# Folding a router into the down projection and re-ordering three queues of a mixer kernel

## The chip, the core and the metric

The kernel runs on one core of a Trainium2 chip. The metric is the device time of one launch in microseconds. Five engines work from queues of their own, each in its written order: TensorE (PE, with its weight loads as PEld), VectorE (DVE), ScalarE (ACT), GpSimd (POOL) and SyncE (SP, which issues DMAs). They wait for each other by semaphores alone; nothing re-orders the work at run time.

## The reference

Token ids `x` (8 sequences of 2048) pick rows of a table of 1250 x 128. One layer follows: a normalised mixer with a residual, then a normalised mixture of experts with a residual.

```python
h = pe[x]                                        # 8 x 2048 x 128
h = h + mixer(layernorm(h))                      # mLSTM, chunkwise
h = h + experts(layernorm(h))

# mixer: x_up = x @ W_up.T, split in x_mlstm and x_og (256 each)
#   x_mlstm = silu(causal conv of 4 taps + bias); q, k, v and two gates by matmul
#   8 heads of 32: scores times a decay matrix in a chunk, a state carried between chunks
#   h = num / den; h = (h + skip * x_mlstm) * silu(x_og); return h @ W_down.T
# experts, for every token:
logits = xf @ Wr.T + br                          # 8 experts
probs = softmax(logits); top2_prob, top2_idx = top_k(probs, 2)
y = sum over the two: top2_prob * (gelu(xf @ W1[e] + b1[e]) @ W2[e] + b2[e])
```

Layernorm has no weights: (x - mean) / sqrt(var + 1e-5). All is float32.

## The kernel before

**Tables first.** Since the first layer sees only the 1250 table rows, the normalisation and `W_up` are applied once to the table (lines 593 to 615): `table_x` holds the half that goes into the convolution, `table_po` holds the plain row (128) and silu of the output gate (256). Mixer steps gather rows of both by token id (`gather_x`, `gather_po`).

**Mixer steps.** The sequences are cut into 16 chunks of 128 tokens and two groups of four sequences, 32 steps. A step `st` is written out on each engine as a function `slot(st)`; work of the neighbours is mixed in: `nx` is the next step, `pv`, `pp` and `ppp` the one, two and three steps back. On TensorE: turn the gathered rows, project q and k, turn h of `pv`, project v and gates of `nx`, scores, project `pv` down, scores, then `attend` for four sequences. On VectorE: convolution of `nx` (`convolve`), output gate of `pv`, `weigh_k`, gate biases, the routing of a past step, `weigh_scores` for eight heads, `gate_rows` for `nx` (its last instruction writes `row_stab`), then `sum_heads` 0 to 3 and `normalise`, which begins with the instruction that writes `den` and ends with the one that writes `h_tm`.

**The loop around `decay`.** `row_stab` of the next step is stored to DRAM and read back into all 128 partitions (`stabilisers`, SP, lines 478 to 485); GpSimd sets the half above the diagonal (`mask`, line 1626); ScalarE takes exponentials head by head (`exp_weights`, line 1481), which VectorE multiplies into the scores (line 1018).

**Routing.** After the residual add (`add_residual`, line 1000) a step's rows are measured (`row_moments`), GpSimd takes the inverse root (`scale_rows`), VectorE the bias (`normalise_rows`), ScalarE writes xn (`scale_xn`, line 1496). TensorE then turns xn (`turn_xn`), ScalarE keeps it (`keep_xn`), TensorE multiplies it by the router (`route`), and VectorE keeps the logits in the middle of head sum 3 (`keep_logits`). One step later come `find_top`, `choose`, TensorE's `rank`, `place_rows` and `place_tokens`; a step after that GpSimd scatters the rows to their slots (`scatter_rows`).

**Schedule.** Tokens are routed in four batches. Once a batch's totals are known, `schedule` works out in four parts which expert each tile belongs to; a part a step, called by `parts` in the middle of head sum 3 (lines 1261 to 1265).

**Expert tiles.** 160 tiles of 256 rows follow, each a turn, two matmuls to the hidden layer, gelu, four matmuls back. The routing of the last three steps is laid among the first tiles, at written tile numbers. GpSimd gathers the experts' rows back (`fetch`, line 1670) once a batch's tiles are stored; VectorE adds them to h1.

**What sets the order around the change.** ScalarE's `slot` has `scale_xn(pp)` between the exponentials of heads 4, 5 and those of heads 6, 7, ahead of `log_gates(nx)`. `silu_x` (line 1455) writes `xm`, which has two buffers, and waits until `gate_output` of the step that shares the buffer has read it (`skip_mixed`, written with y_s, line 969).

Of the kernel before, what the change touches and what calls it, by code (L numbers as in the profile page):

```python
# [81 lines left out]
def build(nc, x, pe, w_up, w_q, w_k, w_v, w_ig, b_ig, w_fg, b_fg, conv_w, conv_b, skip, w_down, w_r, b_r, w1, b1, w2, b2, out):  # L82
# [15 lines left out]
    PO = D + INNER  # L98
# [3 lines left out]
    NE, _, FH = w1.shape  # L102
    FK = FH // P
# [30 lines left out]
    with ExitStack() as ctx:  # L134
# [13 lines left out]
        wr = sb("wr", [P, NE])  # L148
        brb = sb("brb", [P, NE])
# [19 lines left out]
        h1_sb = [sb(f"h1_sb{g}", [P, G, D]) for g in range(2)]  # L169
# [7 lines left out]
        xnT = sb("xnT", [P, GT])  # L177
# [51 lines left out]
        with ExitStack() as mixer_ctx:  # L229
# [11 lines left out]
            wd = mix("wd", [P, KT, D])  # L241
# [12 lines left out]
            xm = [mix(f"xm{g}", [P, KT, GT]) for g in range(2)]  # L254
# [38 lines left out]
        weights_in = sem("weights_in")  # L293
        pe_in = sem("pe_in")
# [102 lines left out]
        xn_T = sem("xn_T")  # L397
        xn_T_kept = sem("xn_T_kept")
        logits_out = sem("logits_out")
# [14 lines left out]
        WEIGHTS_IN = 16 * (7 + 2 * KT + 2 * G + 2)  # L414
# [13 lines left out]
        PEELED = 24  # L428
# [25 lines left out]
        def _(sp):  # L454
            sp.dma_start(pe_sb[:, :, :], pe.rearrange("(t p) d -> p t d", p=VR)).then_inc(pe_in, 16)
            sp.dma_start(wup[:, :], w_up).then_inc(wup_in, 16)
            sp.dma_start(ids_i[:, :], x.rearrange("b (c t) -> (b c) t", t=L)).then_inc(ids_in, 16)
            for dst, src in ((wq, w_q), (wk, w_k), (wd, w_down)):
                sp.dma_start(dst[:, :, :], src.rearrange("(k p) n -> p k n", p=P)).then_inc(weights_in, 16)
# [9 lines left out]
            sp.dma_start(wr[:, :], w_r).then_inc(weights_in, 16)  # L469
# [5 lines left out]
            sp.wait_ge(tpe_kept, 1)  # L475
            sp.dma_start(table_po.rearrange("(t p) n -> p t n", p=VR), tpo_sb[:, :, :]).then_inc(table_po_out, 16)
# [10 lines left out]
            def store_h1(st):  # L487
                wait(sp, h1_summed, 1, st, 1)
                dst = h1[st.g * G:(st.g + 1) * G, bass.ds(st.c * L, L), :]
                sp.dma_start(dst.rearrange("b t d -> t b d"), h1_sb[st.g][:, :, :]).then_inc(h1_stored[st.g], 16)  # L490
# [103 lines left out]
        def _(pe_):  # L594
# [3 lines left out]
            for t in range(VT + 1):  # L598
# [5 lines left out]
                if t == 0:  # L604
                    pe_.wait_ge(wup_in, 16)
                    continue
# [4 lines left out]
                T.matmul(bank[2 + (t - 1) % 2][0:VR, :], emb_nT[:, (t - 1) % 2, :], wup[:, :], start=True, stop=True).then_inc(up_done, 1)  # L611

            pe_.wait_ge(ids_float, 1)
# [3 lines left out]
            def turn_x(st):  # L617

                wait_dma(pe_, x_rows_in, st, G)
                for k in range(KT):  # L620
                    if k == 0:
                        wait(pe_, state_kept, G, st.before, 3)
                    else:
                        wait(pe_, row_steps, 5, st.prev, 1)
                        if st.prev.exists and st.prev.prev.exists and st.prev.prev.prev.exists:
# [107 lines left out]
            def attend(st, b, between=None):  # L733
# [32 lines left out]
                if between is not None:  # L766
                    between()
# [939 lines left out]
```

## Time and profile before

| | |
|---|---|
| median of three runs | 1758.69 us (1757.79 to 1760.94) |
| profiled execution, its own time | 1758.59 us |
| its span, first to last instruction | 1756.7 us |
| busy: TensorE, weight loads | 1464.5 us, 1223.4 us |
| busy: VectorE, ScalarE, GpSimd | 1336.9 us, 856.1 us, 927.1 us |
| mean granted TensorE clock | 0.935 of full speed |

Busy time counts instructions on the engine's data path, not its waits or its issuing of DMAs. In the rows further down a line such as L1018 is the line of the kernel, `out<-in` are the program's names, and square brackets tell how long the engine had been idle and what released it.

### The profile page before, as it was taken

What the parts mean: (1) busy time and instruction counts of PE and PEld (TensorE: products, weight loads), DVE (VectorE), ACT (ScalarE), POOL (GpSimd) and SP (SyncE); (2) the same over time, 40 slices, a digit from 0 to 9 for tenths busy, and PEclk for the clock granted to TensorE, in tenths of its full rate; (3) what the DMA queues carried; (4) which work ended last, traced back from release to release, by engine and by line L of the source; (5) the groups of instructions that cost most, each with busy time, mean ns of one, the idle gap of its engine ahead of it and who ended that gap; (6) DMA issues with size and microseconds to landing.
All of it is one profiled execution on the core that took longest, in us unless ns stands there. A gap on an engine that the chain in (4) does not pass through costs nothing. (4 is left out here: it accounts for less than half of the span.)

```text
span 1756.7 us, 34371 instructions
## 1 busy us (share of the span) xinstructions
PE 1464.5 (83%) x10695; PEld 1223.4 (70%) x10695; DVE 1336.9 (76%) x4332; ACT 856.1 (49%) x2191; POOL 927.1 (53%) x883
## 2 busy tenths in 40 slices
PE   3489899999898899988888998988888899999800
PEld 1267787777776777777666777777777799999700
DVE  5268888888888888888888888888875667777622
ACT  1266655666655556665555565655533444444300
POOL 0243345655544555555444555554462237777776
PEclk8689999999999999999999999999989999999955
DMA  2432233223333323333343333333423457778742
GB/s 80 157 118 92 91 127 116 102 103 113 118 115 121 129 97 103 108 118 108 112 124 120 104 102 103 114 118 122 144 61 106 148 173 236 238 235 242 210 117 82
DMA packets 155800, 225.14 MB, mean 128 GB/s; under 512 B 24255, under 2 KB 132837, under 8 KB 151525
## 3 DMA queue, kind: packets, MB, share of 16 engines
q1 hardware_dynamic: 101669, 125.90, 21.2%
q0 software_dynamic: 30912, 76.07, 15.0%
q10 hardware_dynamic: 23040, 20.98, 3.6%
q8 instruction: 88, 1.44, 0.3%
q14 instruction: 91, 0.75, 0.1%
HBM read 160.29 MB, written 62.58 MB: 127 GB/s over the span
## 5 line engine op out<-in xcount | busy, mean ns | idle before, releaser
L1626 POOL TENSOR_SCALAR_AFFINE_SELECT decay<-decay 128x2048 f32<-128x2048 f32 x64 | 126.9, 2001 | 463.0 <-DMA decay<-stab_dram 463.0
L1638 POOL DMA_INDIRECT slot_in<-xn,slot_i x256 | 268.5, 1049 | 121.9 <-issue 74.0
L1481 ACT ACTIVATE decay<-decay,cols 128x128 f32<-128x128 f32 x1024 | 308.6, 387 | 38.0 <-POOL decay L1626 38.0
L1670 POOL DMA_INDIRECT expert_rows<-slot_out,out_slots x256 | 244.7, 956 | 119.6 <-issue 76.8
L738 PE MATMUL bank<-v,decay 128*128 128x132 f32 x2048 | 288.8, 289 | 15.4 <-DVE decay L1018 15.4
L738 PEld LDWEIGHTS bank<-v,decay 128*128 128x128 f32 x2048 | 261.9, 199 | 20.9 <-DVE decay L1018 18.8
L1559 ACT ACTIVATE hidden<-bank,w_now 128x256 f32<-128x256 f32 x320 | 134.6, 471 | 193.3 <-PE bank L866 147.5
L1018 DVE TENSOR_TENSOR decay<-bank,decay 128x512 f32<-128x512 f32 x256 | 165.0, 685 | 52.3 <-ACT decay L1481 50.3
L866 PE MATMUL bank<-tile_xT,w_now 128*128 128x256 f32 x640 | 168.2, 386 | 6.2 <-DVE tile_xT L1310 5.4
L873 PE MATMUL bank<-w_all,hidden 128*128 x1280 | 170.9, 277 | 2.1 <-ACT hidden L1559 2.1
L1609 POOL DMA_INDIRECT x_rows<-table_x,ids_T x132 | 125.6, 951 | 71.4 <-issue 39.9
L873 PEld LDWEIGHTS bank<-w_all,hidden 128*128 128x128 f32 x1280 | 156.8, 193 | 2.9 <-issue 2.8
L686 PE MATMUL bank<-wvg,xm 128*128 128x272 f32 x512 | 130.9, 410 | 21.1 <-ACT xm L1455 19.2
L1609 POOL DMA_INDIRECT po_rows<-table_po,ids_T x128 | 125.7, 982 | 38.5 <-issue 38.5
L644 PE MATMUL bank<-xm,wq 128*128 128x512 f32 x256 | 126.1, 638 | 20.4 <-DVE osum L1057 20.4
L962 DVE SCALAR_TENSOR_TENSOR conv<-bank,taps,conv 128x512 f32<-128x512 f32 x192 | 129.4, 744 | 1.1
L686 PEld LDWEIGHTS bank<-wvg,xm 128*128 128x128 f32 x512 | 92.6, 193 | 53.4 <-ACT xm L1455 28.6
L866 PEld LDWEIGHTS bank<-tile_xT,w_now 128*128 128x128 f32 x640 | 110.3, 193 | 16.7 <-DVE tile_xT L1310 7.3
L1310 DVE COPY tile_xT<-bank 128x256 f32<-128x256 f32 x160 | 67.9, 424 | 67.7 <-PE bank L857 64.4
L711 PE MATMUL bank<-qT,kT 32*128 32x128 f32 x2048 | 115.8, 286 | 2.9 <-DVE decay L1018 2.3
L1066 DVE TENSOR_TENSOR state<-bank,state_d 32x66 f32<-32x66 f32 x512 | 112.9, 220 | 5.2
L644 PE MATMUL bank<-xm,wk 128*128 128x512 f32 x256 | 115.1, 592 | 0.0
(178 smaller groups left out, 2676.0 us busy)
## 6 DMA issues: line engine op xcount, KB each, us to landing
decay<-stab_dram SPq DMA_DIRECT2D x32, 2048.0 KB, 7.2
tile_rows<-slot_in SPq DMA_DIRECT2D x160, 128.0 KB
slot_out<-tile_out ACTq DMA_DIRECT2D x160, 128.0 KB
h<-h_sb SPq DMA_DIRECT2D x32, 256.0 KB, 2.5
h_again<-h SPq DMA_DIRECT2D x32, 256.0 KB, 3.7
out<-out_rows SPq DMA_DIRECT2D x32, 256.0 KB
slot_in<-zero_rows SPq DMA_DIRECT2D x33, 128.0 KB, 2.7
slot_in<-xn,slot_i POOLq DMA_INDIRECT x256, 2.2
```

Of the source, the lines that this page charges most:

```text
L644: last = T.matmul(SC[at + m][:, :], w[:, k, m * P:(m + 1) * P], xm[st.g][:, k, :], start=k == 0, stop=k == KT - 1)
L686: last = T.matmul(OX[b % 2][:, 0:INNER + 2 * NH], xm[st.g][:, k, b * L:(b + 1) * L], wvg[:, k, :], start=k == 0, stop=k == KT - 1)
L738: last = T.matmul(o[:, k * HPK * E1:(k + 1) * HPK * E1], decay[st.g][:, b * NH + k * HPK + r, 0:L], v1[st.g][:, b, k, r, :, :].rearrange(" ...
L866: T.matmul(bank[1 + t.g + 2 * k][:, 0:TR], w1_now[t.n % AHEAD][:, k * P:(k + 1) * P], tile_xT[t.g][:, :], start=True, stop=True).then_inc( ...
L873: last = T.matmul(bank[6 + t.g][:, r * P:(r + 1) * P], hidden[t.g][:, k, r * P:(r + 1) * P], w2_all[:, bass.ds(e, 1), k * D:(k + 1) * D].r ...
L962: V.scalar_tensor_tensor(at, PJ[k][:, :].rearrange("p (b t) -> p b t", b=G), taps[:, k, TAPS - 1 - by:TAPS - by], at, ALU.mult, ALU.add).t ...
L1018: V.tensor_tensor(e, SC[r][:, :].rearrange("p (b t) -> p b t", b=G), e, ALU.mult).then_inc(sd_ready, 1)
L1481: last = A.activation(e, e, ACT.Exp, bias=cols[st.g][:, 0, b * NH + h:b * NH + h + 1])
L1559: A.activation(hidden[t.g][:, k, :], bank[1 + t.g + 2 * k][:, 0:TR], ACT.Gelu, bias=w1_now[t.n % AHEAD][:, FH + k:FH + k + 1]).then_inc(ge ...
L1609: Q.indirect_dma_start(out=rows[st.g][:, b, :], out_offset=None, in_=table[:, :], in_offset=bass.IndirectOffsetOnAxis(ap=ids_T[:, st.c, at ...
L1638: Q.indirect_dma_start(out=slot_in[:, :], out_offset=bass.IndirectOffsetOnAxis(ap=slot_i[st.g][:, j:j + 1], axis=0), in_=xn[st.g][:, j % G ...
L1670: Q.indirect_dma_start(out=expert_rows[st.n % AHEAD][:, j, :], out_offset=None, in_=slot_out[0:rows, :], in_offset=bass.IndirectOffsetOnAx ...
```

## The change

The router is folded. Layernorm takes the mean off and scales: logits = rstd * (h1 - mean) @ Wr + br = rstd * (h1 @ Wc) + br, where Wc is Wr with each column's mean taken off. h1 is the table row plus y @ W_down, so eight columns are added to both: `W_down @ Wc` beside `wd`, and `pe @ Wc` beside the table row. `wd` is now 136 columns wide (`DE`), and so are h1 and the first part of `table_po`. TensorE's `turn_xn` and `route`, ScalarE's `keep_xn` and the buffer `xnT` are gone; VectorE scales eight columns of h1 by rstd and adds the bias. As 4 x 136 columns do not fit a bank, the fourth sequence of the down projection goes to another (`OX[1]`), with new waits. The routing that came three steps behind (`ppp`) now comes two behind (`pp`), and two steps instead of three are routed among the tiles, at earlier tile numbers.

The schedule parts are called between head sums 0 and 1, a step earlier; `scale_xn` stands at the end of ScalarE's `slot`; `xm` has three buffers. Cut to the core:

```diff
@@ weights and tables, ahead of the first step
+                    T.matmul(bank[5][:, 0:NE], ones_pp[:, :], wr[:, :], start=True, stop=True).then_inc(router_summed, 1)
+                T.matmul(bank[4][0:VR, (t - 1) * NE:t * NE], emb_nT[:, (t - 1) % 2, :], wr_centred[:, :], start=True, stop=True)
+            V.scalar_tensor_tensor(wr_centred[:, :], bank[5][:, 0:NE], -1.0 / D, wr[:, :], ALU.mult, ALU.add).then_inc(router_centred, 1)
+            V.tensor_tensor(tpo_sb[:, :, D:DE], bank[4][0:VR, 0:VT * NE].rearrange("p (t e) -> p t e", e=NE),
+                            spread[:, :].unsqueeze(2).broadcast_to([VR, VT, NE]), ALU.mult).then_inc(trouter_kept, 1)
+            V.tensor_copy(wd[:, :, D:DE], bank[5][:, 0:KT * NE].rearrange("p (k e) -> p k e", k=KT)).then_inc(down_router_kept, 1)
...
@@ TensorE, project_down
+                    if st.n < NSTEP - 2:
+                        wait(pe_, gates_biased, G, st.next.next, G)
+                        wait(pe_, v_kept, G, st.next.next, G)
...
+                    to = PJ[0][:, b * DE:(b + 1) * DE] if b < G - 1 else OX[1][:, 0:DE]
-                        last = T.matmul(PJ[0][:, b * D:(b + 1) * D], y[:, k, b * L:(b + 1) * L], wd[:, k, :], start=k == 0, stop=k == KT - 1)
+                        last = T.matmul(to, y[:, k, b * L:(b + 1) * L], wd[:, k, :], start=k == 0, stop=k == KT - 1)
@@ TensorE, attend: the wait for h1_summed of st.prev moves ahead of the state's matmuls
@@ TensorE, slot
-                if pp.exists:
-                    turn_xn(pp, None if is_last(st) else nx)
-                attend(st, 3, lambda: route(pp) if pp.exists else None)
+                attend(st, 3)
@@ VectorE, add_residual
+                V.tensor_tensor(h1_sb[st.g][:, 0:G - 1, :], PJ[0][:, 0:(G - 1) * DE].rearrange("p (b d) -> p b d", b=G - 1), po_rows[st.g][:, 0:G - 1, 0:DE], ALU.add)
+                V.tensor_tensor(h1_sb[st.g][:, G - 1, :], OX[1][:, 0:DE], po_rows[st.g][:, G - 1, 0:DE], ALU.add).then_inc(h1_summed, 1)
@@ VectorE, keep_logits
-                wait(dve, logits_out, 1, st, 1)
+                wait(dve, ln_scaled, 1, st, 1)
+                V.tensor_tensor(logits[:, :, :], h1_sb[st.g][:, :, D:DE], ln_rstd[:, :].unsqueeze(2).broadcast_to([P, G, NE]), ALU.mult).then_inc(logits_scaled, 1)
+                wait(dve, logits_scaled, 1, st, 1)
+                V.tensor_tensor(logits[:, :, :], logits[:, :, :], brb[:, :].unsqueeze(1).broadcast_to([P, G, NE]), ALU.add).then_inc(top_steps, 1)
@@ VectorE, slot
-                if ppp.exists:
-                    find_top(ppp)
+                if pp.exists:
+                    keep_logits(pp)
+                    find_top(pp)
...
+                    place_tokens(pp)
+                    probabilities(pp)
+                parts(st)
                 sum_heads(st, 1)
...
-                sum_heads(st, 3, between)
+                sum_heads(st, 3)
@@ VectorE, among the tiles: place_rows of the last step but one at tile 1, row_moments(LAST) 2, place_tokens 3,
@@ keep_logits and find_top(LAST) 4, choose 5, place_rows 7, place_tokens 8, schedule 9 to 12; PEELED = 16 for 24
@@ ScalarE, silu_x
-                    wait(act, skip_mixed, KT, st.before, k + 1)
+                    wait(act, skip_mixed, KT, st.before.prev, k + 1)
@@ ScalarE, slot
-                if pp.exists:
-                    scale_xn(pp)
                 if not is_last(st):
                     log_gates(nx)
-                if ppp.exists:
-                    exp_top(ppp)
+                if pp.exists:
+                    exp_top(pp)
                 exp_weights(st, range(LATE, NH))
                 if not is_last(st):
                     exp_rows(nx)
-                if pp.exists:
-                    keep_xn(pp)
+                if pp.exists:
+                    scale_xn(pp)
```

## Rows read from the trace of the kernel before

**Rows 1.** Answers for one line each: durations in ns (min/median/max), first and last start

```profile
L1081 DVE TENSOR_TENSOR h_tm<-osum,den x32: 1224/1225/1226, 123.3 to 1313.9; 128x1024 f32<-128x1024 f32 x32
...
L1072 DVE SCALAR_TENSOR_TENSOR den<-osum x32: 214/560/1982, 120.7 to 1312.8; 128x32 f32<-128x32 f32 x32
```

**Rows 2.** Waits by pair, VectorE, whole span: total us, times, longest

```profile
DVE decay L1018 <- ACT decay L1481: 50.3, 65, 1.8
...
DVE osum L1057 <- PE bank L738: 18.5, 22, 1.6
```

**Rows 3.** VectorE in order of time, one step: start us, us, instruction, [idle before]

```profile
780.34 0.17 DVE L981 TENSOR_TENSOR gates<-bank,gbias 128x16 f32<-128x16 f32 x1 [0.15 <-ACT v L1462]
...
783.12 0.17 DVE L981 TENSOR_TENSOR gates<-bank,gbias 128x16 f32<-128x16 f32 x1 [0.45 <-ACT v L1462]
...
791.26 0.69 DVE L1018 TENSOR_TENSOR decay<-bank,decay 128x512 f32<-128x512 f32 x1 [1.16 <-ACT decay L1481]
...
792.43 0.69 DVE L1018 TENSOR_TENSOR decay<-bank,decay 128x512 f32<-128x512 f32 x1 [0.47 <-ACT decay L1481]
```

**Rows 4.** ScalarE in order of time, the same step

```profile
777.22 1.38 ACT L1455 ACTIVATE xm<-conv,convb 128x512 f32<-128x512 f32 x2 [1.34 <-DVE y_s L969]
...
788.17 1.63 ACT L1496 ACTIVATE xn<-h_sb,ln_bias,ln_rstd 128x128 f32<-128x128 f32 x4
...
789.97 2.43 ACT L1481 ACTIVATE decay<-decay,cols 128x128 f32<-128x128 f32 x8
```

**Rows 5.** All engines in order of time, from row_stab to `den` of another step

```profile
1030.36 0.95 POOL L1609 DMA_INDIRECT x_rows<-table_x,ids_T  x1 [0.30 <-issue]
...
1033.79 0.27 DVE L1034 TENSOR_TENSOR row_stab<-row_b,row_m 32x128 f32<-32x128 f32 x1
...
1042.94 3.97 POOL L1626 TENSOR_SCALAR_AFFINE_SELECT decay<-decay 128x2048 f32<-128x2048 f32 x2 [11.63 <-DMA decay<-stab_dram]
...
1046.27 0.71 DVE L1072 SCALAR_TENSOR_TENSOR den<-osum 128x32 f32<-128x32 f32 x1
```

**Rows 6.** Groups of VectorE by line: count, busy us, mean ns, idle before

```profile
L1177 DVE TENSOR_SCALAR tiles_i<-total_up 128x8 int32<-128x8 int32 x4 | 5.8, 1440 | 0.1
...
L1189 DVE TENSOR_TENSOR row_by<-shift 128x7 f32<-128x7 f32 x4 | 2.4, 596 | 0.1
```

**Rows 7.** One schedule instruction, in a step and among the tiles

```profile
614.70 1.95 DVE L1193 TENSOR_TENSOR past_by<-past,row_by 128x8 f32<-128x8 f32 x1
...
1381.08 0.16 DVE L1193 TENSOR_TENSOR past_by<-past,row_by 128x8 f32<-128x8 f32 x1
```

**Rows 8.** TensorE's first projection in order of time; last, a stretch: busy, clock, DMA

```profile
846.78 5.37 PE L644 MATMUL bank<-xm,wq 128*128 128x512 f32 x8 [2.11 <-DVE osum L1057]
...
889.22 6.50 PE L644 MATMUL bank<-xm,wq 128*128 128x512 f32 x8 [3.23 <-DVE osum L1057]
...
1008.23 3.65 PE L644 MATMUL bank<-xm,wq 128*128 128x512 f32 x8
...
889.20:895.00 5.80, 5.78 (x7) 2.51 (x8) 5.48 (x14) 2.32 (x7) 4.38 (x6) 0.51 0.10 34
```

**Rows 9.** Answer for the line of the last gathers: ns, first and last start

```profile
L1670 POOL DMA_INDIRECT expert_rows<-slot_out,out_slots x256: 942/945/1092, 1427.0 to 1749.2; - x128
```

**Rows 10.** TensorE in order of time, among the first tiles

```profile
1337.76 0.63 PE L776 MATMUL bank<-ident,xn 128*128 128x128 f32 x4 [0.49 <-ACT xn L1496]
...
1342.18 0.96 PE L784 MATMUL bank<-wr,xnT 128*128 128x8 f32 x8
...
1357.18 0.63 PE L776 MATMUL bank<-ident,xn 128*128 128x128 f32 x4 [0.86 <-ACT xn L1496]
```

**Rows 11.** More groups of VectorE by line

```profile
L1000 DVE TENSOR_TENSOR h_sb<-bank,po_rows 128x512 f32<-128x512 f32 x32 | 22.1, 690 | 0.8 <-PE bank L697 0.8
...
L1116 DVE TENSOR_TENSOR below_top<-top_v 128x32 f32<-128x32 f32 x32 | 5.5, 173 | 0.0
...
L1072 DVE SCALAR_TENSOR_TENSOR den<-osum 128x32 f32<-128x32 f32 x32 | 22.9, 714 | 1.0
```

More of the change, by code:

```diff
@@ L168, in build @@
         ident = sb("ident", [P, P])
-        h1_sb = [sb(f"h1_sb{g}", [P, G, D]) for g in range(2)]
+        h1_sb = [sb(f"h1_sb{g}", [P, G, DE]) for g in range(2)]
         ln_stats = sb("ln_stats", [P, G, 6])
@@ L253, in build @@
             conv = [mix(f"conv{g}", [P, KT, G, L + TAPS - 1]) for g in range(2)]
-            xm = [mix(f"xm{g}", [P, KT, GT]) for g in range(2)]
+            xm = [mix(f"xm{g}", [P, KT, GT]) for g in range(3)]
             qT = mix("qT", [P, KT, GT])
@@ L610, in _ @@
                     pe_.wait_ge(tog_kept, t - 2)
+                T.matmul(bank[4][0:VR, (t - 1) * NE:t * NE], emb_nT[:, (t - 1) % 2, :], wr_centred[:, :], start=True, stop=True)
                 T.matmul(bank[2 + (t - 1) % 2][0:VR, :], emb_nT[:, (t - 1) % 2, :], wup[:, :], start=True, stop=True).then_inc(up_done, 1)
+            for k in range(KT):
+                last = T.transpose(bank[6][:, k * P:(k + 1) * P], wd[:, k, 0:D], ident[:, :])
+            last.then_inc(down_T, 1)
+            pe_.wait_ge(down_T_kept, 1)
+            for k in range(KT):
+                last = T.matmul(bank[5][:, k * NE:(k + 1) * NE], wd_T[:, k, :], wr_centred[:, :], start=True, stop=True)
+            last.then_inc(down_router, 1)
             pe_.wait_ge(ids_float, 1)
@@ L624, in turn_x @@
                         wait(pe_, row_steps, 5, st.prev, 1)
-                        if st.prev.exists and st.prev.prev.exists and st.prev.prev.prev.exists:
-                            wait(pe_, top_steps, 4, st.prev.prev.prev.prev, 1)
                     for b in range(G):
@@ L750, in attend @@
                 wait(pe_, state_kept, G, st.before, b + 1)
+                if b == 0:
+                    wait(pe_, h1_summed, 1, st.prev, 1)
                 for k in range(KT):
@@ L765, in attend @@
                     wait(pe_, sd_ready, NH, st, NH)
[L766 to L767 removed]
                 own(1).then_inc(heads_out, 1)
[L770 to L785 removed]
             def rank(st):
                 wait(pe_, onehot_ready, 1, st, 1)
[L790 to L791 removed]
+                if st.n < NSTEP - 2:
+                    wait(pe_, k_tm_kept, 2, st.next.next, 2)
                 T.matmul(PJ[1][:, 0:G * NE], earlier[:, :], chosen[:, :, :].rearrange("p b e -> p (b e)"), start=True, stop=False)
@@ L1213, in parts @@
                 for b in range(NB - 1):
-                    part = st.n - 2 * CUTS[b + 1] - 3
+                    part = st.n - 2 * CUTS[b + 1] - 2
                     if 0 <= part < 4:
```

217 lines of the change are left out of this document (84 added, 133 removed).

## The prediction

> **What bounds the kernel now.** I read the page's busy line first: no engine is full over the whole span, so each stage has to be read by itself. There are two: 32 mixer steps, then 160 expert tiles.
>
> The mixer's period comes from one instruction that runs once in a step, the one that writes h_tm: first at 123.3, last at 1313.9, 31 periods of 38.4 us [rows 1]. Next I went through one step in order of time, engine by engine. VectorE works almost without a gap and waits in three places. It waits for ScalarE's exponentials of heads 6 and 7, 1.16 and 0.47 us [rows 3], in total 50.3 us in 65 waits, two in each step [rows 2]. The cause stands in ScalarE's queue: the four instructions that scale xn, 1.63 us, sit ahead of these exponentials [rows 4]. It waits before the gates, 0.15 us at the first and 0.45 at the last of four in the step shown, since ScalarE's activated input (xm) came 1.34 us late, behind VectorE's y_s [rows 3, 4]. And the last head sum waits for TensorE, 18.5 us in 22 waits [rows 2], behind the router's matmuls.
>
> A second loop runs beside it: row_stab, its copy through DRAM into `decay`, GpSimd's mask, then VectorE's `den`. In the step shown row_stab ends at 1034.06 and the mask at 1046.91, 12.85 us later, and `den`, 0.21 us alone, begins at 1046.27 and ends at 1046.98, with the mask [rows 5]. Over all steps it takes 0.21 to 1.98 us, 0.56 at the median [rows 1]. So between row_stab and `den` a faster VectorE gains nothing; the step gets shorter by what is saved between `den` and the next row_stab, and by what holds `den` beyond the mask's end.
>
> In the expert stage GpSimd sets the end: 256 gathers from 1427.0 to 1749.2 [rows 9], 1.26 us from one to the next. They can begin once tile 39 is stored; the whole stage moves with that.
>
> **The change part by part.** The sum is made against the profiled execution, 1758.59 us (span 1756.7), which lies 0.1 us under the median of 1758.69.
>
> *Scaling moved behind ScalarE's step.* Without the 1.63 us ahead of them, log_gates and the last two exponentials come 1.6 us earlier. VectorE's two waits (1.63 us) go. They stand between `den` and row_stab, so this counts in full. What is late next is head 7 itself, by some 0.15 us. The scaling goes into the time after exp_rows, where ScalarE waited until TensorE had turned xn; the scatter that reads xn is issued a step later, behind the mask. Cost there: nothing. If that cover were gone, 1.63 us a step would come back.
>
> *Third buffer.* xm no longer waits for y_s, so the 1.34 us goes [rows 4]; gates 0, though, then follow VectorE's own k_tm directly and win only their 0.15, and the third gate product, which needs their bank, the same. I take 0.15 us.
>
> *Folded router inside a step.* On TensorE the turning of xn (0.63) and the routing (0.96) go, by the same instructions in the expert stage [rows 10]; both stood between row_stab and `den`, where the mask is last: nothing, but `den` is then reached earlier and waits longer. project_down gets 136 columns for 128: four matmuls of 128 columns take 0.63 [rows 10], its sixteen about 2.5, so between nothing and 8/128 of that, 0.16, beside VectorE's work. On VectorE the residual add becomes two, of 408 and 136 columns: from 0.69 [rows 11] to about 0.8, so +0.1. The logits become two small instructions, each near the 0.17 of below_top [rows 11], placed ahead of find_top; +0.4 with the gap between them, of which the 0.45 before the last gates [rows 3] covers all. Uncovered it would be 12 us in all. TensorE's new waits in project_down are for gates and v, which VectorE and ScalarE finish before it gets there; behind it queue rank and the second score half. So per step 1.63 + 0.15 - 0.1, taken as 1.6, in the 29 steps that scale: **46 us**.
>
> *Schedule parts.* Three batches of four parts lie in the mixer, 12 steps. Of a batch's 18 instructions, eight groups of four, from L1177 at 5.8 us to L1189 at 2.4 (30.3 together), average near 1 us [rows 6], though one of them takes 0.16 in the expert stage and 1.95 in a step [rows 7]. Less the fourth batch, at 0.17 each, and their own 0.17, that is 24.8 us of being held, as `den` is, by the mask, plus 18 x 0.16 x 3 = 8.6 of work. Of these 33 us some 0.8 in each of 12 steps only filled the wait for TensorE before the last sum (18.5/22, [rows 2]), 9.7; and 0.8 in each would have been spent in `den` anyway (32 at the group's mean of 0.71 [rows 11], less 0.21, over the 20 steps without parts). 33.4 - 9.7 - 9.7 = **14 us**. Between sums 0 and 1 GpSimd waits for the copy, so the parts run at 0.16 each, at most 0.9 us a step, under `den`'s wait.
>
> At this place a rule is to be weighed. The Trainium skill, page "SBUF — State Buffer", section "Who interferes with whom", says that a VectorE instruction with two SBUF inputs contends with a GpSimd instruction that reads SBUF, and the one that comes second waits for the whole of the other. The held parts, and `den` after they have moved, agree. It also speaks against the new logits, both with two SBUF inputs, as GpSimd issues gathers and scatters there that read their indices from SBUF. The rows say otherwise: below_top, of two SBUF inputs and at that very place, keeps a mean of 0.17 [rows 11]. By the rows the logits cost nothing; by the rule they are the last rival below.
>
> *TensorE's clock.* After steps with parts the first projection ran at a granted clock near 0.5, the lower of the two levels, 1.2 GHz: 5.37 us where 3.65 is usual, and 6.50 once [rows 8]. There were four such steps, three of the milder kind; before each TensorE had waited over 2 us for the last head sum [rows 8]. Without these waits I take back 3 x 1.72 + 2.85 = 8 us and, since a shorter wait of about 1 us now stands there in every step (the routing is gone), I give 2 of it back: **6 us**.
>
> *Expert stage.* Two steps are routed in it and not three. On TensorE's path go two turnings with the wait for xn (0.49 + 0.63 and 0.86 + 0.63) and two routings of 0.96 [rows 10]: 4.5 us, and one rank, two small products put at 0.5. All of it lies ahead of tile 39: **5 us**. The last mixer step gains the routing's 0.96 at its last sum and loses 0.4 to the logits: 0.5.
>
> *Ahead of the first step.* Ten small matmuls join a loop that TensorE bounds; four of that size took 0.96 [rows 10], so 10 x 0.24 = 2.4, and 0.3 for the centred weights: **-2.7**. The folded weights follow beside the table's store.
>
> Sum: 46 + 14 + 6 + 5 + 0.5 - 2.7 = 69, so 1758.6 - 69 = **1690 us**.
>
> **The rivals.**
> *The copy gets later.* GpSimd's last gather ends at 1031.31, 2.75 us before row_stab's end [rows 5]; the change brings row_stab 1.6 us closer to it. If the gathers' landing then delays the copy by as much, the first term goes: 1690 + 46 = 1736. For: `den`'s spread shows masks late by up to 1.77 us [rows 1]. Against: the gathers are all issued by then. 7%.
> *More is gained.* The gates' waits go too, 0.5 us a step: 29 x 0.5 = 15, 1675. For: xm has 1.3 us of lead. Against: the gates share two banks with the products. 15%.
> *The clock falls in every step (the slower one).* Place: the first projection, after TensorE's new idle time in front of it. At 6.50 for 3.65 us it is 2.85 a step, 29 x 2.85 = 83, and the 6 are not won: 1690 + 89 = 1779. It decides from 69/29 = 2.4 us a step. For: four steps did it [rows 8]. Against: they had waited over 2 us, and here it is about 1. 3% for that, and 5% for the 1.72 of the milder case, 1690 + 50 + 6 = 1746.
> *The scaling was not the cause.* If log_gates waits for the sigmoid, not the scaling, heads 6 and 7 stay late: same 1736. Against: these exponentials begin 0.17 us after the scaling's end [rows 4]. 2%.
> *The logits wait for GpSimd.* Two waits of up to one gather (0.95, [rows 5]) less 0.45 of cover: 1.45 x 29 = 42, 1732. By the page's rule this would be so; the row is against it [rows 11]. 3%.
>
> **How the numbers follow.** The forecast has 65%, its own range 1674 to 1706. The range of 1660 to 1720 takes in the case of more gain and leaves out the others, 20 in 100. A repeat of this kernel can tell 0.2%, 3.5 us, from no change. Faster 0.95, same 0.02, slower 0.03.
>
> **What would show it.** Right: the wait of VectorE for ScalarE's exponentials falls from 50.3 us to under 10; xm waits for conv, not y_s; no schedule instruction in a step over 0.3 us, and `den` near 1.5 in every step; h_tm's period near 36.3; first gather near 1358. Wrong: a period over 37.5; logits over 0.3 us; L644's first projections over 5 us in many steps; a copy that takes the mask's end beyond 14 us after row_stab.

## The result, and the profile after

The changed kernel takes **1675.96 us** at the median of four runs (1673.73 to 1680.98), the kernel before 1759.41 (1757.79 to 1760.94) beside it: a ratio of **0.953**, with a 95% interval of 0.9506 to 0.9554. The profiled execution took 1676.81 us (span 1674.9), 81.8 less than that of before; 69 had been forecast, 1690 us with a range of 1660 to 1720.

First the waits by pair, VectorE and then ScalarE, whole span (total us, times, longest):

```profile
DVE gates L978 <- ACT v L1448: 32.4, 45, 3.4
...
DVE osum L1055 <- PE bank L760: 4.0, 4, 1.3
...
DVE decay L1016 <- ACT decay L1467: 2.7, 8, 0.6
```

```profile
ACT decay L1467 <- POOL decay L1598: 58.5, 32, 12.8
...
ACT xm L1441 <- DVE conv L959: 3.8, 1, 3.8
```

VectorE's wait for the last exponentials fell from 50.3 us to 2.7, its wait for TensorE before the last head sum from 18.5 to 4.0 [rows 2], and xm no longer waits for y_s [rows 4]. Then the lines of h_tm, `den` and the last gathers (ns min/median/max, first and last start), and groups of VectorE by line (count, busy us, mean ns, idle before):

```profile
L1079 DVE TENSOR_TENSOR h_tm<-osum,den x32: 1224/1225/1226, 123.4 to 1234.7; 128x1024 f32<-128x1024 f32 x32
...
L1070 DVE SCALAR_TENSOR_TENSOR den<-osum x32: 213/1210/2077, 121.6 to 1233.7; 128x32 f32<-128x32 f32 x32
...
L1639 POOL DMA_INDIRECT expert_rows<-slot_out,out_slots x256: 948/955/1070, 1342.1 to 1667.3; - x128
```

```profile
L1103 DVE TENSOR_TENSOR logits<-logits,brb 128x32 f32<-128x32 f32 x32 | 6.2, 193 | 1.1
L1101 DVE TENSOR_TENSOR logits<-h_sb,ln_rstd 128x32 f32<-128x32 f32 x32 | 5.8, 181 | 0.0
...
L1177 DVE TENSOR_SCALAR tiles_i<-total_up 128x8 int32<-128x8 int32 x4 | 0.9, 232 | 0.1
```

Against [rows 1, 6, 9]: h_tm's period is (1234.7 - 123.4) / 31 = 35.8 us, before 38.4; `den`, 0.21 us by itself, now takes 1.21 at the median, before 0.56, since VectorE comes to it earlier by more than the mask does; the schedule instruction of 1440 ns takes 232; the first gather starts at 1342.1, before at 1427.0. The new logits take 0.18 and 0.19 us.

Last, one step, all engines in order of time (start us, us, instruction, idle before):

```profile
587.82 2.00 POOL L1598 TENSOR_SCALAR_AFFINE_SELECT decay<-decay 128x2048 f32<-128x2048 f32 x1
588.72 1.16 DVE L1070 SCALAR_TENSOR_TENSOR den<-osum 128x32 f32<-128x32 f32 x1
...
590.75 1.22 DVE L1079 TENSOR_TENSOR h_tm<-osum,den 128x1024 f32<-128x1024 f32 x1
591.04 1.85 POOL L1610 DMA_INDIRECT slot_in<-xn,slot_i  x1 [0.20 <-issue]
...
610.98 0.95 POOL L1581 DMA_INDIRECT x_rows<-table_x,ids_T  x1 [0.30 <-issue]
612.63 0.27 DVE L1032 TENSOR_TENSOR row_stab<-row_b,row_m 32x128 f32<-32x128 f32 x1
...
621.57 3.97 POOL L1598 TENSOR_SCALAR_AFFINE_SELECT decay<-decay 128x2048 f32<-128x2048 f32 x2 [9.64 <-DMA decay<-stab_dram]
624.24 1.37 DVE L1070 SCALAR_TENSOR_TENSOR den<-osum 128x32 f32<-128x32 f32 x1
```

Three distances in such rows carry the rest of this document. **A** is from `den`'s end to row_stab's end: 612.90 - 589.88 = 23.0 us. **P** is from row_stab's end to `den`'s start: 11.3. **M** is from row_stab's end to the mask's end: 12.6. `den` waits where P is shorter than M; then the step is about A + M. The last gather ends 0.97 us ahead of row_stab's end.

The mask is two instructions of 2.0 us each. In five of the 29 steps measured below it comes so late (M there from 13.4 to 15.5 us) that `den` is held little or not at all (0.21 to 0.41 us) and the instruction behind it is, for 1.9 to 2.0 us where it takes 0.19; in the last of the five the next one is held too (1.92 for 0.18). Such a hold, 1.7 us or more, counts in A. One such step of the changed kernel:

```profile
260.97 3.97 POOL L1598 TENSOR_SCALAR_AFFINE_SELECT decay<-decay 128x2048 f32<-128x2048 f32 x2 [10.46 <-DMA decay<-stab_dram]
262.79 0.25 DVE L1070 SCALAR_TENSOR_TENSOR den<-osum 128x32 f32<-128x32 f32 x1
263.07 1.91 DVE L1072 TENSOR_TENSOR den<-den,cols 128x32 f32<-128x32 f32 x1
```

### The profile page after: what moved, and what is told of

The parts are those of the page before. It is cut to its first block and busy times, and to the rows that moved or that the text cites. A ratio compares the mean times of both kernels' runs of the same rounds, so it can differ in the third digit from the quotient of the medians.

```text
span 1674.9 us, 33576 instructions
## 1 busy us (share of the span) xinstructions
PE 1407.2 (84%) x10339; PEld 1168.6 (70%) x10339; DVE 1341.7 (80%) x4400; ACT 833.8 (50%) x2159; POOL 934.2 (56%) x883
## 5 line engine op out<-in xcount | busy, mean ns | idle before, releaser
L1610 POOL DMA_INDIRECT slot_in<-xn,slot_i x256 | 273.8, 1069 | 77.7 <-issue 74.3
L760 PE MATMUL bank<-v,decay 128*128 128x132 f32 x2048 | 272.2, 281 | 12.3 <-DVE decay L1016 11.9
L760 PEld LDWEIGHTS bank<-v,decay 128*128 128x128 f32 x2048 | 248.2, 191 | 21.0 <-DVE decay L1016 17.6
L1425 ACT ACTIVATE conv<-bank,taps 128x512 f32<-128x512 f32 x64 | 40.8, 686 | 261.8 <-PE bank L649 261.7
L1581 POOL DMA_INDIRECT po_rows<-table_po,ids_T x128 | 125.0, 977 | 38.6 <-issue 38.4
L663 PE MATMUL bank<-xm,wq 128*128 128x512 f32 x256 | 120.1, 612 | 3.5 <-DVE osum L1055 3.5
L734 PEld LDWEIGHTS bank<-qT,kT 32*128 32x128 f32 x2048 | 105.9, 187 | 16.2 <-issue 11.9
```

The lines of the kernel that those rows point to most:

```text
L734: one = T.matmul(SC[r][:, b * L:(b + 1) * L], kT[rows, k, b * L:(b + 1) * L], qT[rows, k, b * L:(b + 1) * L], start=True, stop=True)
L760: last = T.matmul(o[:, k * HPK * E1:(k + 1) * HPK * E1], decay[st.g][:, b * NH + k * HPK + r, 0:L], v1[st.g][:, b, k, r, :, :].rearrange(" ...
L1581: Q.indirect_dma_start(out=rows[st.g][:, b, :], out_offset=None, in_=table[:, :], in_offset=bass.IndirectOffsetOnAxis(ap=ids_T[:, st.c, at ...
L1610: Q.indirect_dma_start(out=slot_in[:, :], out_offset=bass.IndirectOffsetOnAxis(ap=slot_i[st.g][:, j:j + 1], axis=0), in_=xn[st.g][:, j % G ...
```

## The experiments

Each kernel was timed in turn with the kernel before on one chip, where the latter took 1759 to 1767 us at the median; so ratios are compared, and 0.01 is 17.6 us. A, P and M are medians and the step a mean over 29 steps, from the third on (steps 2 to 30, counted from 0), each worked out from the starts and ends of `den`, row_stab, the mask and h_tm in the kernel's trace.

| kernel | ratio, 95% interval | A | P | M | step |
|---|---|---|---|---|---|
| before | 1 | 24.61 | 12.20 | 13.21 | 38.66 |
| changed | 0.953, 0.9506 to 0.9554 | 23.01 | 11.41 | 12.71 | 36.08 |
| u_scale | 0.9728, 0.9697 to 0.976 | 24.34 | 11.41 | 12.92 | 37.51 |
| u_parts | 0.9699, 0.9665 to 0.9734 | 24.51 | 11.41 | 12.81 | 37.23 |
| u_xm2 | 0.956, 0.9542 to 0.9577 | 23.30 | 11.41 | 12.78 | 36.34 |
| n_scale | 0.9784, 0.9744 to 0.9823 | 23.31 | 12.20 | 13.32 | 37.37 |
| n_parts | 0.9866, 0.9833 to 0.9898 | 24.59 | 12.21 | 13.17 | 38.00 |
| n_all | 0.9608, 0.9568 to 0.9648 | 22.99 | 12.20 | 13.18 | 36.32 |
| den_psum | 0.9496, 0.9475 to 0.9516 | 24.12 | 11.41 | 13.34 | 35.98 |
| htm_psum | 0.9466, 0.9445 to 0.9487 | 24.14 | 11.42 | 13.43 | 36.06 |
| eps_psum | 0.9435, 0.9409 to 0.946 | 23.53 | 11.42 | 13.47 | 35.52 |
| split_copy | 0.9437, 0.9391 to 0.9483 | 23.22 | 11.83 | 10.86 | 35.61 |
| split_early | **0.9327**, 0.9299 to 0.9354 | 23.20 | 11.22 | 10.89 | 34.99 |

### The scaling, undone and alone

`u_scale`, from the changed kernel:

```diff
                 exp_weights(st, range(MID, LATE))
+                if pp.exists:
+                    scale_xn(pp)
...
                     exp_rows(nx)
-                if pp.exists:
-                    scale_xn(pp)
```

> The changed kernel with one edit undone: xn is scaled ahead of log_gates again. Theory (the four scaling instructions, 1.63 us, ahead of the last two heads' exponentials are what VectorE waited for): VectorE waits again for ScalarE's exponentials, about 1.6 us a step, the time from den's end to row_stab's end goes from 23.0 back to 24.6 us at the median, the time between row_stab and den stays, and 30 x 1.6 = 48 us come back: 1676 + 48 = 1724 us. Rival 1 (the gain came from the folded router, whose turning, copy and routing are gone, and the place of the scaling is of no account): 1676 to 1686. Rival 2 (the scaling is only half the cause, since ScalarE's keep_xn is gone too and it has more slack now): about 1700.

`n_scale`, from the kernel before: the same call moved from ahead of `log_gates` to behind `exp_rows`, ahead of `keep_xn`.

> The kernel before with the scaling alone moved behind the exponentials and exp_rows, the router not folded: TensorE's turning of xn, ScalarE's copy and the routing now wait for it. Theory (the folding is needed to make room for the move): the time from den to row_stab falls by the same 1.6 us to 23.0 us, but the routing stands 1.6 us later in the last head sum, which VectorE waits for; den was held 0.7 us by the mask there, so some 0.9 us of it come on top between row_stab and den: a gain of 0.7 us a step, 20 us, and about 1739 us. Rival 1 (the mask covers the later routing too): the full 46 us, 1713. Rival 2 (the scaling is not the cause): 1759.

VectorE's waits for the exponentials of `u_scale`, then of `n_scale`:

```profile
DVE decay L1016 <- ACT decay L1467: 41.7, 64, 1.2
```

```profile
DVE decay L1018 <- ACT decay L1481: 12.9, 37, 0.6
```

Undone, the move costs 0.0198, 35 us, and A 1.33 us; alone it gains 0.0216, 38 us, and A 1.30. So the scaling was the cause, at 1.3 us a step and not 1.6: alone it takes 37.4 us out of the 50.3, and 12.9 stay, as the last two heads are then late by 0.4 a step themselves. The second theory fell: P stays at 12.20 in `n_scale`. The later routing did not reach VectorE, and the move did not need the folding (its first rival, at the smaller size).

### The third buffer, undone

```diff
-            xm = [mix(f"xm{g}", [P, KT, GT]) for g in range(3)]
+            xm = [mix(f"xm{g}", [P, KT, GT]) for g in range(2)]
...
-                    wait(act, skip_mixed, KT, st.before.prev, k + 1)
+                    wait(act, skip_mixed, KT, st.before, k + 1)
```

> The changed kernel with two buffers for xm again, each filled only after VectorE's y_s of two steps before has read it. Theory (what the third buffer gains is the short wait of the first and third gates, about 0.15 us a step): xm waits for y_s again, 29 x 0.15 = 4 us, 1680 us. Rival 1 (the last gates' wait, 0.5 us a step, hangs on it too): 1676 + 15 = 1691. Rival 2 (the later xm is covered entirely): 1676.

The ratio rises by 0.003, 5 us, and the intervals overlap, so the time alone doesn't tell it from nothing. The trace does: A is 0.29 us longer, and the waits (VectorE, then ScalarE) say where.

```profile
DVE gates L978 <- ACT v L1448: 40.9, 70, 3.4
...
DVE decay L1016 <- ACT decay L1467: 9.8, 29, 0.6
```

```profile
ACT xm L1441 <- DVE y_s L966: 32.7, 30, 1.3
```

The gates' wait grows by 8.5 us and that for the last exponentials by 7.1, and this second one the forecast had not counted. By the order of the queues a late xm makes v late, then the gates, and then the whole of ScalarE's list; no run takes these links one by one. 1.30 for the scaling and 0.29 for the buffer are the 1.60 that A lost.

### The schedule parts, undone and alone

`u_parts`, from the changed kernel; `n_parts` is the reverse edit of the kernel before.

```diff
-                parts(st)
                 sum_heads(st, 1)
...
-                sum_heads(st, 3)
+                sum_heads(st, 3, lambda: parts(st))
```

> The changed kernel with one edit undone: the schedule parts stand in the last head sum again. Theory (they are held there by GpSimd's mask, and the clock falls behind the long wait): schedule instructions of 1 to 2 us return in 12 steps, the time from row_stab to den's end grows by about 1.2 us in each of them (14 us in all), and TensorE's clock falls again to half at the first projection after three or four of them (the before kernel's four steps with that lost 9 us between den and row_stab): 1676 + 14 + 9 = 1699 us. Rival 1 (the held parts cost, the clock stays up since TensorE has no routing left to wait with): 1690. Rival 2 (den waits for the mask anyway by 1.1 us a step, so parts in that time cost almost nothing): 1676 to 1680.

> The kernel before with the schedule parts alone moved between head sums 0 and 1. Theory: no schedule instruction over 0.3 us in a step, 14 us less between row_stab and den in the 12 steps with parts, and no first projection at half clock behind them, 9 us more: 1759 - 23 = 1736 us. Rival 1 (the clock falls still, as it follows the wait for the routing and not the parts): 1745. Rival 2 (what the parts filled was only the wait for TensorE before the last sum, which now stands open): 1755 to 1759.

VectorE and TensorE of `u_parts` in order of time, then a stretch of TensorE's projection (length, busy us of five engines, granted clock, DMA share, GB/s), then the same stretch of work in the changed kernel:

```profile
480.05 1.86 DVE L1177 TENSOR_SCALAR tiles_i<-total_up 128x8 int32<-128x8 int32 x1
...
482.81 5.37 PE L663 MATMUL bank<-xm,wq 128*128 128x512 f32 x8 [2.51 <-DVE osum L1055]
...
522.87 6.25 PE L663 MATMUL bank<-xm,wq 128*128 128x512 f32 x8 [3.56 <-DVE osum L1055]
...
523.30:528.50 5.20, 5.20 (x7) 1.89 (x7) 4.91 (x13) 1.86 (x6) 3.98 (x5) 0.54 0.12 41
```

```profile
588.00 3.67 PE L663 MATMUL bank<-xm,wq 128*128 128x512 f32 x8
...
590.20:593.80 3.60, 3.60 (x10) 1.67 (x9) 3.42 (x8) 3.50 (x11) 3.09 (x3) 1.00 0.05 18
```

Back under the mask, the parts cost 0.0169, 30 us; taken out of the kernel before, they give 0.0134, 24 us. Both have two terms. The holds: P, summed over the 29 steps, is 20 us longer in `u_parts` than in the changed kernel, and 16 shorter in `n_parts` than before. But `den` gives some of it back, as it is held 7.5 us less in `u_parts` and 4.5 more in `n_parts`: from row_stab's end to `den`'s end the parts cost 12.6 and 11.3 us. The clock: nine first projections of `u_parts`, each behind 0.8 to 3.6 us of waiting for VectorE's sum, ran near the lower level of 1.2 GHz (0.54 of full speed in the stretch shown) and took 5.08 to 6.53 us in place of 3.67, 19 us in all; the kernel before had four, 7.9 us. In these steps `n_parts` and the changed kernel have none. The changed kernel has a single one, ahead of the last step and with no parts before it:

```profile
1199.27 5.31 PE L663 MATMUL bank<-xm,wq 128*128 128x512 f32 x8 [2.17 <-DVE osum L1055]
```

So the holds and the clock both cost, and the rivals fell; but of the second rival of `u_parts`, that `den` waits for the mask anyway, some is true (7.5 of 20 us).

### What the folding itself gives

`n_all`: the kernel before with `n_scale`'s and `n_parts`' edits and the third buffer, so that the changed kernel differs from it by the folding alone.

> The kernel before with the three edits that don't fold the router: scaling behind exp_rows, schedule parts between head sums 0 and 1, a third buffer for xm. What is left to the changed kernel (ratio 0.953) is the folding. Theory (the parts of the change add up: scaling alone 0.9784, parts alone 0.9866, the buffer 0.003): ratio 0.962, so that the folding is worth some 16 us, about 12 of it in the last step and the first 40 tiles, where steps are routed. Rival 1 (the folding is worth the 3 us that the prediction's terms gave it, 5 + 0.5 - 2.7): ratio 0.955. Rival 2 (the three need the folding, as the routing keeps TensorE waiting and its clock then falls): ratio over 0.97.

0.0078 is left for the folding, 14 us (5 to 22, with the two intervals added in squares), against 2.8 in the forecast. The traces put it in two places. The tiles take 9 us less, 8 of it within the first 40: 99.9 us from the first turn of tile 0 to that of tile 40 in `n_all`, 91.8 in the changed kernel. And the 29 steps take 7 us less, which the traces explain only in part. P is 0.8 shorter, but that counts only where `den` runs past the mask's end: in `n_all` in seven steps, 1.5 us together, in the changed kernel 0.2. The mask itself ends earlier, by 4 us in all (M's mean is 13.17 in `n_all`, 13.03 in the changed kernel); over before, changed, the three kernels with an edit undone and those three built from the kernel before, this mean runs from 13.03 to 13.33, and what sets it was not found. So the steps' part of the 14 us is not shown to be the folding's work.

### Is `den` held by the mask, and by which form of instruction?

Three variants of the changed kernel read operands of the chain from `den` to h_tm from PSUM. As A counts from `den`'s end, a wait that moves behind `den` is in A here. `den_psum` takes the first two instructions; TensorE puts exp(-m) there by a product with the identity, ahead of `turn_factors`:

```diff
...
+                T.matmul(SC[3][:, 5 * GH:6 * GH], ident[:, :], cols[st.g][:, 2, :], start=True, stop=True).then_inc(floor_out, 1)
...
-                V.scalar_tensor_tensor(den[:, 0, :], dot, -1.0, dot, ALU.mult, ALU.max).then_inc(den_steps, 1)
+                V.scalar_tensor_tensor(SC[3][:, 6 * GH:7 * GH], dot, -1.0, SC[3][:, 5 * GH:6 * GH], ALU.mult, ALU.max).then_inc(den_steps, 1)
...
-                V.tensor_tensor(den[:, 1, :], den[:, 0, :], cols[st.g][:, 2, :], ALU.max).then_inc(den_steps, 1)
+                V.scalar_tensor_tensor(den[:, 1, :], dot, 1.0, SC[3][:, 6 * GH:7 * GH], ALU.mult, ALU.max).then_inc(den_steps, 1)
```

> The changed kernel, with den's first two instructions in another form: TensorE multiplies the step's column of exp(-m) by the identity into free columns of a PSUM bank, and VectorE takes max(-dot, floor) and max(dot, that) with one input from SBUF and one from PSUM, in place of two from SBUF. Theory (VectorE's instruction with two SBUF inputs is held while GpSimd's mask runs, one with an input from PSUM is not): these two take 0.2 us each and end some 0.9 us ahead of the mask, the step for epsilon and the reciprocal follow, and only h_tm, two inputs from SBUF, is held until the mask ends: den's 1.1 us go, h_tm starts 0.7 us earlier against the mask's end, 29 x 0.7 = 20 us, about 1656 us. Rival 1 (any VectorE instruction waits while GpSimd masks): these two are held as before, 1676 to 1680 us. Rival 2 (den is free, but ScalarE's exponentials, which wait for the mask's end, come late in their place): 1670 to 1676.

`htm_psum` also writes the reciprocal to PSUM, from where h_tm reads it.

> As the run before, and the reciprocal is written to PSUM, so that h_tm too has one input from SBUF and one from PSUM. Theory (nothing from den to h_tm is then held by the mask): h_tm starts 12.2 us after row_stab and not at 13.4, 1.2 us a step, 29 x 1.2 = 35 us, about 1641 us. Rival 1 (ScalarE's exponentials behind the mask's end are then the bound: they have little to spare, as in the step from 299 to 324 us of the changed kernel xm follows them without a wait): no more than the run before, 1650 to 1660. Rival 2 (any VectorE instruction is held): 1676 to 1680.

`eps_psum` also has the second of the two instructions write to PSUM, so that the sum with epsilon reads there.

> As the run with h_tm from PSUM, and the sum with epsilon reads its input from PSUM too. In that run this one instruction, SBUF to SBUF with one input, was held until the mask ended (1.69 us where it takes 0.18) and took back what den and h_tm had won. Theory (that hold was all that was left; from den to h_tm nothing waits for the mask now): h_tm starts some 12.2 us after row_stab in every step, and VectorE alone sets the step, 23.0 + 11.4 + 0.4 = 34.8 us: 29 x 1.2 = 35 us, ratio about 0.933. Rival 1 (ScalarE's chain is then the bound: from the mask's end to row_stab it needed 22.6 us in the run before, and the mask ends 12.5 us after row_stab at best): a step of 35.1 to 35.4, ratio 0.940 to 0.945. Rival 2 (GpSimd's gathers, issued behind the mask, fall beside the next copy and delay it by 1 to 1.5 us, as in the runs with den from PSUM): 35.7 or more, ratio 0.946 to 0.950.

The chain in a step of `htm_psum`, then in a step of `eps_psum`, in order of time:

```profile
908.97 3.97 POOL L1607 TENSOR_SCALAR_AFFINE_SELECT decay<-decay 128x2048 f32<-128x2048 f32 x2 [10.77 <-DMA decay<-stab_dram]
...
910.80 0.22 DVE L1079 SCALAR_TENSOR_TENSOR bank<-osum,bank 128x32 f32<-128x32 f32 x1
911.05 0.21 DVE L1081 SCALAR_TENSOR_TENSOR den<-osum,bank 128x32 f32<-128x32 f32 x1
911.29 1.69 DVE L1083 TENSOR_SCALAR den<-den 128x32 f32<-128x32 f32 x1
913.01 0.36 DVE L1085 RECIPROCAL bank<-den 128x32 f32<-128x32 f32 x1
...
913.41 1.22 DVE L1088 TENSOR_TENSOR h_tm<-osum,bank 128x1024 f32<-128x1024 f32 x1
```

```profile
293.96 3.96 POOL L1607 TENSOR_SCALAR_AFFINE_SELECT decay<-decay 128x2048 f32<-128x2048 f32 x2 [9.42 <-DMA decay<-stab_dram]
...
296.17 0.22 DVE L1079 SCALAR_TENSOR_TENSOR bank<-osum,bank 128x32 f32<-128x32 f32 x1
296.42 0.22 DVE L1081 SCALAR_TENSOR_TENSOR bank<-osum,bank 128x32 f32<-128x32 f32 x1
296.67 0.19 DVE L1083 TENSOR_SCALAR den<-bank 128x32 f32<-128x32 f32 x1
296.90 0.36 DVE L1085 RECIPROCAL bank<-den 128x32 f32<-128x32 f32 x1
...
297.30 1.22 DVE L1088 TENSOR_TENSOR h_tm<-osum,bank 128x1024 f32<-128x1024 f32 x1
```

`den` is free at once (0.22 us in the midst of the mask, against 1.21), so the hold depends on where operands lie. But my theory had left out that the sum with epsilon, one input, SBUF to SBUF, is held too: 1.69 us, to the mask's end at 912.94. With its input in PSUM it takes 0.19, and nothing from `den` to h_tm waits.

By the time alone `den_psum` can't be told from the changed kernel, as the intervals overlap; `htm_psum` and `eps_psum` are clear of it. Even so the step of `eps_psum` fell by only 0.56 us of the 1.2 hoped for. In `eps_psum`, steps 3 to 7 show the theory's 34.7 to 35.0 us, with M at 12.7 to 13.2, and steps 11 to 17 take 35.2 to 36.3, with M at 13.8 to 14.8. GpSimd and SP in such a step, in order of time, first `eps_psum`, then the changed kernel:

```profile
603.36 0.95 POOL L1590 DMA_INDIRECT x_rows<-table_x,ids_T  x1 [0.30 <-issue]
604.39 0.27 DVE L1040 TENSOR_TENSOR row_stab<-row_b,row_m 32x128 f32<-32x128 f32 x1
604.72 0.32 SPq L494 DMA_DIRECT2D stab_dram<-row_stab  x1
606.30 0.33 SPq L497 DMA_DIRECT2D decay<-stab_dram  x1
...
614.64 3.97 POOL L1607 TENSOR_SCALAR_AFFINE_SELECT decay<-decay 128x2048 f32<-128x2048 f32 x2 [10.33 <-DMA decay<-stab_dram]
```

```profile
612.96 0.32 SPq L493 DMA_DIRECT2D stab_dram<-row_stab  x1
614.36 0.33 SPq L496 DMA_DIRECT2D decay<-stab_dram  x1
```

The last gather now ends 0.35 us ahead of row_stab, not 0.97, and from the copy's issue to the mask's start it takes 8.34 us, where the changed kernel took 621.57 - 614.36 = 7.21. That looks like the forecast's rival of the later copy, come with the next gain; but the room of 0.9 us does not tell it apart. `den_psum` and `htm_psum` have a room of 0.95 and 1.26 us at the median, as much as the changed kernel (0.96), and their M is 13.3 and 13.4. GpSimd starts its sixteen issues at the mask's end, and they take 21 us; so the copy, the mask and GpSimd's list make a loop of almost VectorE's length. Nor does the room alone explain every step of `eps_psum`: in steps 5 and 6 it is 0.3 us too, and the copy takes 7.2 from its issue. Which transfers are in the copy's way was not sorted out.

How a late mask reaches row_stab, though, the trace does show. In each of steps 11 to 17 row_stab of the next step ends 21.6 us after the mask's end (in the changed kernel 22.8 to 23.5, over all steps), and M + 21.6, 35.4 to 36.4, is about the step. In the step just shown VectorE's only waits on that way are for ScalarE before the gates, 0.83 and 0.70 us; over the whole span they are longer than in the changed kernel (32.4):

```profile
DVE gates L986 <- ACT v L1457: 44.8, 65, 3.4
```

ScalarE's list starts at the mask's end. So this is the first rival, ScalarE's chain, at 21.6 us where it had been put at 22.6, and the late mask of the second rival is what feeds it.

### The mask made earlier: two versions that beat both kernels

`split_copy`, from the changed kernel: the transfer from DRAM into `decay` as two halves, each mask behind its own.

```diff
-                sp.dma_start(decay[st.g][:, :, :].rearrange("p r w -> p (r w)"), stab_dram[st.g].partition_broadcast(P)).then_inc(decay_in[st.g], 16)
+                for j, landed in enumerate((decay_in, decay_in2)):
+                    rows = slice(j * GH // 2, (j + 1) * GH // 2)
+                    sp.dma_start(decay[st.g][:, rows, :].rearrange("p r w -> p (r w)"),
+                                 stab_dram[st.g][j * GH // 2 * L:(j + 1) * GH // 2 * L].partition_broadcast(P)).then_inc(landed[st.g], 16)
...
```

> The changed kernel with the second half of row_stab's copy (DRAM to `decay`, 2 MB) issued as two transfers of half the columns, each with a semaphore of its own, so that GpSimd masks the first half while the second lands. Theory (in the changed kernel the loop of row_stab, copy and mask is as long as VectorE's, and den, ScalarE's exponentials and GpSimd's next scatters all start at the mask's end): the mask ends one half, up to 2.0 us, earlier, about 10.8 us after row_stab and not 12.7; den, 11.33 us after row_stab, is no longer held (1.1 us), and the step falls from 36.1 to about 34.6 us: 29 x 1.3 = 38 us, ratio about 0.932. Rival 1 (a half transfer takes as long to land as the whole, or the second half lands later by what the first gains): no change, 0.953. Rival 2 (the mask is earlier, but GpSimd's gathers then fall beside the copy, as in the runs with den from PSUM): half of it, about 0.943.

M fell from 12.71 to 10.86, as expected, and `den` is not held, but 16 us came and not 38. The first mask now falls on other work; VectorE's line of ln_var in `split_copy`, then in the next run:

```profile
L1097 DVE TENSOR_SCALAR ln_var<-ln_mv 128x4 f32<-128x4 f32 x32 | 17.7, 552 | 1.3
```

```profile
L1097 DVE TENSOR_SCALAR ln_var<-ln_mv 128x4 f32<-128x4 f32 x32 | 5.4, 170 | 1.1
```

`split_early` moves that work ahead of the mask:

```diff
-                sum_heads(st, 1)
-                if not is_last(st):
-                    keep_factors(nx)
                 if pv.exists:
                     row_moments(pv)
+                if not is_last(st):
+                    keep_factors(nx)
+                sum_heads(st, 1)
                 sum_heads(st, 2)
```

> The changed kernel with the copy in two halves, and row_moments and keep_factors moved ahead of head sum 1. In the run with two halves ln_var, one input from SBUF, was held for 0.48 us by the first mask, and den stood 11.8 us after row_stab where it stood 11.33 before. Theory (without that hold den is back at 11.35): 29 x 0.45 = 13 us on top of the two halves, ratio about 0.936. Rival 1 (what stood between the masks is held in another place: the copies of keep_factors wait for TensorE's turned factors or for the mask): no gain, 0.944. Rival 2 (TensorE is next: VectorE's y_s, which waited 0.4 us in most steps there for the turned h, waits longer by what den gains): 0.941 to 0.944.

ln_var is back at 0.17 us, P at 11.22, and the ratio at 0.9327: another 0.011, 19 us, more than the 13 of the hold alone. Three first projections that had slowed in `split_copy`, 4.9 us together, are at full clock in its trace. Against the changed kernel the two edits gain 0.020, some 36 us.

## Why the prediction was right, and where its terms were off

The direction held, and the cause of the largest part. That 81.8 us came where 69 had been forecast has its places in the traces: the 29 steps gave 75 where the terms for them made 66, the last step 4.1 for 0.5, and the start cost 0.1 for 2.7. The terms:

* **Scaling, buffer and residual add: 46 forecast, 46.4 measured** (A's median fell 1.60 us, times 29; added up step by step A fell 49.8, with 7.7 of the clock in it, by `n_parts`, and 6.9 of the new hold behind `den` against it). That the sum came so near is luck, as its split was not right: 1.30 for the scaling and 0.29 for the buffer, against 1.63 and 0.15. The step that missed is "what is late next is head 7 itself, by some 0.15 us": alone, heads 6 and 7 stay 0.4 us late. What takes that away is the buffer and the folding together: VectorE's wait for them is 12.9 us in `n_scale`, 10.4 with the buffer (`n_all`), 9.8 with the folding but not the buffer (`u_xm2`), and 2.7 with both.
* **Schedule parts: 14 forecast, 11 to 13 measured** (from row_stab's end to `den`'s end, `n_parts` and `u_parts`). The 14 was 23.7 off P less 9.7 that `den` would wait instead; both were too large, P fell 16 and `den` took 4.5, and the errors cancel in part. The reason was too narrow: it named instructions with two inputs from SBUF, but L1177, the longest of [rows 6], has one. Both forms are held.
* **TensorE's clock: 6 forecast, 7.9 in the projections' excess** [rows 8]. The 2 us given back for a new wait in every step were wrong in steps 2 to 30. A wait does stand in nearly every step, but ahead of the turning of the gathered rows, `PE bank L649 <- DVE state L1064: 38.0, 28, 1.6`, and no first projection behind it is slow; that for the last sum is 3.5 us over the whole of the changed kernel. Only ahead of the last step did it come, 1.6 us (the line at 1199.27).
* **Folding: 2.8 forecast (5 + 0.5 - 2.7), about 14 measured**, the largest miss. The tiles gave 7.5 to 8 and not 5 (5.7 and 8.2, counted from the last h_tm to the first gather, against the kernel before and `n_all`); the forecast had only TensorE's instructions and waits in it, and what the third routed step costs VectorE among the tiles was left out. That VectorE's share is the rest was not tried. Inside the steps "nothing" was 7 us by the traces, for the most part a mask that ends earlier, with no reason found. The 2.7 us ahead of the first step can't be seen: the first projection of q starts 0.9 us later, the first h_tm at 123.4 against 123.3, and the four kernels that begin as before start that projection between 76.1 and 78.3.
* **Last step: 0.5 forecast, 4.1 in the two traces**; but that step, which no copy follows, takes 27 to 34 us over the thirteen traces without an order that fits the edits. This is scatter, and nothing is built on it. So are the gathers, 3.0 us longer in all here (326.1 against 323.1 us) and 323 to 331 in the others.

The rival of more gain named 1675 us, within 1 us of the measured time, but its cause is not the one that gave it. VectorE's wait for the gates did fall, from 52.8 us in 100 waits to 32.4 in 45; in `n_all` it is 46.9, and A there is the same as in the changed kernel (22.99 and 23.01), so what the logits filled of it gained nothing.

Of the signs set down ahead, `den` near 1.5 us in every step did not come (0.21 to 2.08), the first gather came at 1342.1 and not near 1358, and the mask's end passed 14 us after row_stab in one step (15.5).

The logits' rival is settled: 0.18 and 0.19 us, with scatters and gathers issued beside them, so the row of below_top [rows 11] was the right one to go by, and the rule weighed there did not reach this case. The rival of the later copy did not come: M fell from 13.21 to 12.71. That 0.9 us of room kept it off is not shown; a later mask did take half of the gain of `eps_psum`.

## What to carry to other kernels

Look at what stands between a short consumer and its input in an in-order queue: four instructions of 1.6 us, moved behind the last thing that another engine waits for, were worth more than 30 us. Before taking work off the engine that seems to bound a loop, work out the length of every other loop that starts at the same event; here copy, mask and gathers stood within 1 us of VectorE's list, and copy, mask and ScalarE's list within 2. Freeing VectorE of the mask's holds gained 0.0095 (`eps_psum`), and making the mask earlier 0.020 (`split_early`). An edit that only shortens an engine's way to a held instruction still buys cover, which a later edit can spend.

## What the runs showed of the hardware

* While GpSimd's mask runs, VectorE is held by the whole of a mask instruction in two forms: two inputs from SBUF (`den`, up to 2.08 us for 0.21; in nine steps of `den_psum` h_tm, 2.5 to 2.6 for 1.22), and one input, SBUF to SBUF, of TENSOR_SCALAR (1.69 us for 0.19). The same with an operand in PSUM is not held (0.22, 0.19), nor is RECIPROCAL from SBUF to SBUF (0.35 in `den_psum`, from 588.34 on, while the mask runs to 590.22). The Trainium skill, page "SBUF — State Buffer", section "Who interferes with whom", has both forms, the second among those that can use both port pairs; the forecast had weighed the first alone, and the traces agree with each.
* It works the other way round too. In the changed kernel the first scatter behind the mask takes 1.85 us where the others take 0.97, in step after step, as VectorE's h_tm runs beside it (0.93 us of it in the step shown, 591.04 to 591.97). An engine's issue of a gather or scatter, then, can be held too. The variants settle that it is h_tm's operands: in `htm_psum` and `eps_psum`, where h_tm reads one of its two inputs from PSUM, 31 gathers and scatters run beside it for over 0.2 us, and none of the mixer's takes over 1.14 us.
* Two half transfers issued together land hardly later than one whole: in a step of `split_copy` the masks start 6.3 and 8.8 us after row_stab (612.26 and 614.73, row_stab's end at 605.93), in the changed kernel the one behind the whole transfer 8.7.
